# Graph message passing on one core: node sums kept in SBUF, and transposes interleaved with core matmuls

### What is the reference?

```python
ei = jnp.concatenate([x[src], edge_attr], axis=-1)          # 106250 x 320
core = jnp.maximum(ei @ W1 + b1, 0.0) @ W2 + b2
gate = jax.nn.sigmoid(ei @ Wg + bg)
agg = jax.ops.segment_sum(gate * core, dst, num_segments=x.shape[0])
out = agg + x
mu = jnp.mean(out, axis=-1, keepdims=True)
var = jnp.var(out, axis=-1, keepdims=True)
out = (out - mu) * jax.lax.rsqrt(var + EPS) * gamma + beta
x = _layernorm(x + out, axis=-1)
```

### Which lines change?

The node sums are kept in SBUF (`node_sum`, 50 blocks of 128 nodes). For each window SyncE moves two adjacent blocks into `part_sum`; VectorE adds the window sum to them, masked by row, and SyncE moves them back. ScalarE's copy of the sum and GpSimd's indirect DMA are gone; `dst_rel` becomes the node's row within its block plus one (zero where out of the window). In `row_cycle` all eight transposes of the HI half are issued beside core matmuls of LO, and the eight of LO beside core matmuls of HI; the front's last HI matmuls come after most of the core. VectorE starts on the first half of a quad's messages when its first PSUM bank is ready (`core_first`). The normalization reads the sums where they lie, and GpSimd adds beta to x.

```diff
 def row_cycle(ps, b, i, n):
...
+                if n != 3:
+                    pe.wait_ge(trans_lo_passed, ps * (QUADS - 4) + (b * RING + (i - 3)))
                 for k in range(4):
                     front_part(LO, p, 8 + k)
                     front_part(HI, p, k)
...
                 front_part(HI, p, 5).then_inc(h_ready, 1)
+                pe.wait_ge(c_seeded, q * 2 - 1)
                 for k in range(5):
                     segment_part(LO, o, 2 + k, j)
+                    core_part(HI, o, 0, k)
+                segment_part(LO, o, 7, j).then_inc(seg_done, 1)
+                core_part(HI, o, 0, 5)
+                pe.wait_ge(c_seeded, q * 2)
+                for k in range(5):
+                    core_part(LO, o, 1, k)
+                    core_part(HI, o, 0, 6 + k)
+                core_part(LO, o, 1, 5)
+                core_part(HI, o, 0, 11).then_inc(core0_passed, 1)
+                for k in range(5):
+                    core_part(LO, o, 1, 6 + k)
                     front_part(HI, p, 6 + k)
-                segment_part(LO, o, 7, j).then_inc(seg_done, 1)
+                core_part(LO, o, 1, 11).then_inc(core1_passed, 1)
                 front_part(HI, p, 11).then_inc(g_ready, 1)
-                pe.wait_ge(c_seeded, q * 2)
-                for k in range(11):
-                    core_part(LO, o, 0, k)
-                    core_part(HI, o, 1, k)
+                pe.wait_ge(core0_passed, passed)
+                core_part(LO, o, 0, 0)
                 pe.wait_ge(hlo_done, q * 2 + 2)
                 pe.wait_ge(gathered[ni], (ps * USES[ni] + nb) * 64 + 64)
-                core_part(LO, o, 0, 11)
-                core_part(HI, o, 1, 11).then_inc(core_passed, 1)
-                for k in range(4):
-                    transpose_part(LO, ni, 2 + k // 2, k % 2)
-                    mm = transpose_part(HI, ni, k // 2, k % 2)
-                mm.then_inc(trans_passed, 1)
-                pe.wait_ge(core_passed, ps * (QUADS - 4) + (b * RING + (i - 2)))
-                for k in range(11):
-                    core_part(LO, o, 1, k)
-                    core_part(HI, o, 0, k)
-                pe.wait_ge(trans_passed, ps * (QUADS - 4) + (b * RING + (i - 2)))
-                core_part(LO, o, 1, 11)
-                core_part(HI, o, 0, 11).then_inc(core_ready, 1)
-                for k in range(4):
-                    transpose_part(LO, ni, k // 2, k % 2)
-                    transpose_part(HI, ni, 2 + k // 2, k % 2)
+                for k in range(5):
+                    core_part(LO, o, 0, 1 + k)
+                    for u in range(k * 8 // 5, (k + 1) * 8 // 5):
+                        mm = transpose_part(HI, ni, u // 2, u % 2)
+                mm.then_inc(trans_hi_passed, 1)
+                pe.wait_ge(core1_passed, passed)
+                for k in range(5):
+                    core_part(LO, o, 0, 6 + k)
+                    core_part(HI, o, 1, k)
+                core_part(LO, o, 0, 11).then_inc(core_first, 1)
+                core_part(HI, o, 1, 5)
+                pe.wait_ge(trans_hi_passed, passed)
+                for k in range(5):
+                    core_part(HI, o, 1, 6 + k)
+                    for u in range(k * 8 // 5, (k + 1) * 8 // 5):
+                        mm = transpose_part(LO, ni, u // 2, u % 2)
+                mm.then_inc(trans_lo_passed, 1)
+                core_part(HI, o, 1, 11).then_inc(core_ready, 1)
...
 def message(q, p, first=False):
-                dve.wait_ge(core_ready, q + 1)
...
                 for half in range(2):
                     t = slice(half * 2, half * 2 + 2)
+                    dve.wait_ge((core_first, core_ready)[half], q + 1)
...
+            def add_sum(q, gc, g):
+                dve.wait_ge(seg_done, q + 1)
+                dve.wait_ge(part_loaded, gc * 16 + 16)
+                for i in range(2):
+                    last = nc.vector.scalar_tensor_tensor(out=part_sum[:, i, :], in0=ps_sum, scalar=sum_rows[:, i, bass.ds(g, 1)],
+                                                          in1=part_sum[:, i, :], op0=ALU.mult, op1=ALU.add)
+                last.then_inc(sum_added, 1)
...
 def dve_cycle(ps, b, i, n=RING, last=False):
...
                     msg_low(q - 2)
+                if n >= RING - 1 and i % QPG == QPG - 1:
+                    g = b * 2 + (i // QPG - 1)
+                    add_sum(q - QPG, ps * WINS + g, g)
...
 def _(sp):
...
+                for g in range(WINS):
+                    k = sp.value_load(sum_block[0:1, g:g + 1], min_val=0, max_val=NB - 2)
...
+                        sp.wait_ge(part_stored, ps * (16 * WINS) + 16 * g)
...
+                    sp.dma_start(part_sum[:], node_sum[:, bass.ds(k, 2), :]).then_inc(part_loaded, 16)
...
+                    sp.wait_ge(sum_added, ps * WINS + (g + 1))
...
+                    sp.dma_start(node_sum[:, bass.ds(k, 2), :], part_sum[:]).then_inc(part_stored, 16)
...
 def _(pool):
...
-                        add_sum(ps, (o - RING - 5) // QPG)
...
+                nc.gpsimd.tensor_tensor(v, v, beta_b[0:rows, None, :].to_broadcast([rows, R, H]), ALU.add).then_inc(n_xb_done, 1)
```

More of the change, by code:

```diff
@@ L50 @@
 NR = 3
-NS = 8
-TS = NS
+TS = 8
 NCHUNKS = N // (P * NR)
@@ L224, in gnn_program @@
         n_applied = sem("n_applied")
-        n_stored = [sem(f"n_stored{i}") for i in range(NS)]
+        n_stored = sem("n_stored")
         xT_v = xT.rearrange("(c p) n -> p c n", c=2)
@@ L231, in gnn_program @@
         STATS_AT = (10, 20, 24)
+        SUM_EARLY, SUM_STEP = 4, 4
+        SUM_LATE = range(SUM_EARLY * XC, N // P, SUM_STEP)
+        SUM_LOADS = SUM_EARLY + len(SUM_LATE) + 2
         def x_rows(c):
-            if c < NS:
+            if c < NXC:
                 return n_x[:, c]
-            i, half = (TAIL + (c - NS) // 2) % RING, (c - NS) % 2
-            return n_x_late[:, i, half * NR * H:(half + 1) * NR * H].rearrange("p (r h) -> p r h", h=H)
+            if c < NCHUNKS:
+                i, at = (TAIL + (c - NXC) // 2) % RING, (c - NXC) % 2 * NR * H
+                return n_x_late[:, i, at:at + NR * H].rearrange("p (r h) -> p r h", h=H)
+            i, at = (TAIL + RING - 1) % RING, 2 * NR * H
+            return n_x_late[:, i, at:at + H].rearrange("p (r h) -> p r h", h=H)
         def skewed(steps):
@@ L308, in _, with sum_start, sum_start_rest @@
                 sp.dma_start(b2_b[:, t, :], b2[None, :].to_broadcast([P, H])).then_inc(consts_loaded, 16)
[L310 to L319, removed]
+            def sum_start(first, last):
+                whole = min(last, N // P)
+                sp.dma_start(node_sum[:, first:whole, :], x[first * P:whole * P, :].rearrange("(k p) f -> p k f", p=P)).then_inc(
+                    node_sum_set, 16)
+            def sum_start_rest():
+                rest, split = N // P * P, NREST // 16 * 16
+                sp.wait_ge(consts_set, 1)
+                sp.dma_start(node_sum[0:split, N // P, :], x[rest:rest + split, :]).then_inc(node_sum_set, 16)
+                sp.dma_start(node_sum[split:NREST, N // P, :], x[rest + split:N, :]).then_inc(node_sum_set, 16)
             for t in range(NT):
@@ L329, in _ @@
                                  xT_v[:, :, (c + 2) * XN:(c + 2) * XN + n]).then_inc(x_loaded[c % 2], 16)
-                if tt == 5 and c + 1 < XCHUNKS:
-                    sum_start(c + 1)
+                if tt == 5 and c < SUM_EARLY:
+                    sum_start(c * XC, (c + 1) * XC)
                 sp.wait_ge(table_biased, t + 1)
@@ L337, in _, with load_ea, load_x, load_x_late @@
             sp.dma_start(beta_b[:], beta[None, :].to_broadcast([P, H])).then_inc(scales_loaded, 16)
+            def load_ea(g, h, n=QPG):
+                for a in range(2):
+                    sp.dma_start(ea_raw[a * DE:(a + 1) * DE, h, 0:n],
+                                 eaT[g * QPG:g * QPG + n, :, a * 2 * P:(a + 1) * 2 * P].rearrange(
+                                     "q d e -> d q e")).then_inc(ea_loaded[h], 16)
+            def load_x(c):
+                for rows, R, at in norm_parts(c):
+                    sp.dma_start(x_rows(c)[rows, 0:R, :], x[at, :].rearrange("(r p) f -> p r f", r=R)).then_inc(n_x_loaded[c], 16)
+            def load_x_late(ps, j):
+                sp.wait_ge(h_ready, ps * QUADS + (QUADS - RING + 1 + j))
+                waited()
+                sp.wait_ge(g_seeded, ps * QUADS + (QUADS - RING + 1 + j))
+                for c in range(NXC + 2 * j, NXC + 2 * j + 2):
+                    load_x(c)
+                if j == RING - 1:
+                    load_x(NC - 1)
+            def waited():
+                sp.sem_inc(sync_waited, 1)
+            for h in range(2):
+                load_ea(h, h)
+            for k, first in enumerate(SUM_LATE):
+                if k:
+                    sp.wait_ge(h_ready, k)
+                sum_start(first, first + SUM_STEP)
+            sum_start_rest()
             more = passes(sp)
@@ new lines, in _ @@
+                sp.wait_ge(windows_set, ps + 1)
```

(84 more changed lines are left out.)

160 lines of the change are left out of this document (81 added, 79 removed).

### Where does the old version spend its time?

One profiled execution on the slowest core, in us unless ns is written; L12 is line 12 of the kernel. 1 busy time (PEld: TensorE's weight loads), 2 busy tenths in 40 slices (PEclk: granted clock), 3 DMA queues, 4 the chain that ended last, 5 costly groups with the idle time before them and its releaser, 6 DMA issues.

```text
span 1453.7 us, 55031 instructions
## 1 busy us (share of the span) xinstructions
PE 1332.6 (92%) x21772; PEld 1313.9 (90%) x21772; DVE 1151.3 (79%) x2066; ACT 1143.4 (79%) x1721; POOL 1004.7 (69%) x912
## 2 busy tenths in 40 slices
PE   5969999999999999999999999999999999999500
PEld 4759999999999999999999999999999999999500
DVE  3537888888888888888888888888888888888897
ACT  2118888888888888888888888888888888888478
POOL 1447777777777777777777777777777777777100
PEclk9989999999999999999999999999999999999855
DMA  8987777777777777777777777777777777778544
GB/s 283 350 269 218 202 204 203 202 202 202 203 203 204 204 203 203 203 203 203 202 203 204 204 203 203 203 202 203 204 204 203 203 203 202 203 204 280 156 152 147
DMA packets 125304, 303.56 MB, mean 209 GB/s; under 512 B 19010, under 2 KB 57372, under 8 KB 125153
## 3 DMA queue, kind: packets, MB, share of 16 engines
q0 software_dynamic: 76640, 227.34, 57.8%
q1 hardware_dynamic: 48337, 75.53, 16.1%
q10 hardware_dynamic: 288, 0.26, 0.1%
HBM read 274.48 MB, written 34.97 MB: 213 GB/s over the span
## 4 chain that ended last, share of the span: by engine, by line
PE 90%; DVE 5%; DMA 3%; ACT 1%; issue 0%; POOL 0%; SPq 0%; DVEq 0%; ACTq 0%; POOLq 0%
PE ps_cb L663 42%; PE ps_sb L655 14%; PE ps_hb L647 11%; PE ps_gb L650 9%; PE ps_hb L637 7%; PE ps_hb L563 4%; DVE n_sum L947 1%; DVE n_sum L934 1%; DVE n_bn L910 1%; PE ps_cb L613 1%; DMA node_table<-n_sum 1%; DMA x_raw<-in_xT 1%; DMA node_sum<-win_sum,sum_idx 1%; DMA gat<-node_table,src_idx 0%; DVE n_x_late L979 0%
## 5 line engine op out<-in xcount | busy, mean ns | idle before, releaser
L1010 POOL DMA_INDIRECT gat<-node_table,src_idx x832 | 866.5, 1042 | 269.0 <-issue 251.7
L663 PE MATMUL ps_cb<-w_hi,h_hi 64*128 64x256 f32 x3264 | 501.6, 297 | 0.0
L663 PE MATMUL ps_cb<-w_hi,h_lo 64*128 64x256 f32 x3264 | 476.8, 282 | 0.0
L663 PE MATMUL ps_cb<-w_lo,h_hi 64*128 64x256 f32 x3264 | 470.5, 278 | 0.0
L655 PE MATMUL ps_sb<-m_hi,sel 64*128 64x256 f32 x1632 | 424.9, 291 | 0.0
L819 DVE TENSOR_TENSOR msg<-ps_cb,gate 128x512 f32<-128x512 f32 x416 | 267.9, 686 | 181.3 <-PE ps_cb L663 176.9
L655 PE MATMUL ps_sb<-m_lo,sel 64*128 64x256 f32 x1632 | 404.2, 278 | 0.0
L430 ACT ACTIVATE ps_cb<-b_b 128x512 f32<-128x512 f32 x416 | 248.7, 598 | 168.1 <-DVE msg L819 167.1
L663 PEld LDWEIGHTS ps_cb<-w_lo,h_hi 64*128 64x128 f32 x3264 | 317.4, 185 | 0.0
L663 PEld LDWEIGHTS ps_cb<-w_hi,h_lo 64*128 64x128 f32 x3264 | 317.0, 185 | 0.3
L850 DVE SCALAR_TENSOR_TENSOR h_lo<-ps_hb,h_hi 128x512 fp32r<-128x512 f32 x416 | 283.8, 685 | 41.4 <-ACT h_hi L435 37.5
(11 more groups left out here) (107 smaller groups left out, 2883.9 us busy)
## 6 DMA issues: line engine op xcount, KB each, us to landing
ea_raw<-in_eaT SPq DMA_DIRECT2D x138, 192.0 KB
gat<-node_table,src_idx POOLq DMA_INDIRECT x832
node_table<-n_sum SPq DMA_DIRECT2D x49, 256.0 KB, 6.7
n_sum<-node_sum SPq DMA_DIRECT2D x16, 384.0 KB, 3.7
out<-n_sum SPq DMA_DIRECT2D x16, 384.0 KB, 2.3
x_raw<-in_xT SPq DMA_DIRECT2D x6, 896.0 KB, 10.2
node_sum<-in_x SPq DMA_DIRECT2D x6, 896.0 KB
n_x<-in_x SPq DMA_DIRECT2D x8, 384.0 KB, 8.0
```

The source lines that it names most:

```text
L663: return nc.tensor.matmul(ps_c[:, bank * 2 + t, :], a[rows, p, bank, c, t * P:(t + 1) * P], w[rows, c, :], start=False, stop=(k == 11 and ...
L1010: nc.gpsimd.indirect_dma_start(gat[:, i, t, :], None, node_table, bass.IndirectOffsetOnAxis(ap=src_idx[:, col:col + 1], axis=0)).then_inc( ...
```

### How long did it take before?

| what | value |
|---|---|
| time of the profiled execution, and its span | 1455.73 us, 1453.7 us |
| TensorE matmuls busy | 1332.6 us (92%) |
| TensorE weight loads busy | 1313.9 us (90%) |
| VectorE busy | 1151.3 us (79%) |
| ScalarE busy | 1143.4 us (79%) |
| GpSimd busy | 1004.7 us (69%) |
| chain that ended last | TensorE 90%, VectorE 5%, DMA 3%, ScalarE 1% |
| mean granted TensorE clock | 0.964 |

### What was expected?

The prediction took TensorE to bound the main loop, busy 92% of the span. Its terms summed as 1455.6 - 30 + 7 - 9 + 3 = 1427 us, 8 times in 10 between 1402 and 1468 us.

### Did it help?

Run time stayed within half a per cent, up by 0.26%.

The changed kernel took 1460.42 us (median of 20 runs, 1457.44 to 1465.19), the kernel before 1456.15 us (20 runs); the ratio is 1.0026, 95% interval 1.0014 to 1.0038. So it is slightly slower, within 0.5%. The profiled execution took 1462.94 us with a span of 1461.1 us, 7.4 us over the span before.

The account below looks back on a forecast made before the run.

Parts of the forecast that it names:

- The transposes: TensorE main loop: sixteen transposes beside ten core matmuls of the other half, 0.15 us less a quad, about 30 us.
- the prediction's terms for the old quad: Main loop before: 44 matmul pairs, 5.15 us, and two blocks of eight transposes, 0.74 us, of 6.02 us a quad.
- The way to a slower kernel that the prediction feared: Main loop: transposes run in turn with the other half's matmuls, 0.28 us more a quad, 1484 us; slower in all 0.2.
- The wait for the sum on VectorE: Start of every third quad: TensorE waits 0.1 us for VectorE's two sums (0.75 us), 69 windows, 7 us back.
- Behind the loop: After the loop: HBM addition (3.91 us) and load (3.24 us) become one addition and one SBUF move, some 4 us less.
- Normalization and setup: Six beta additions leave VectorE's chain, 5 us less; the setup's extra index operations give back 3 us.

### Why the time came out slightly slower and not 2% faster

**The main cause.** The change has two parts that cancel. The new order of the TensorE instructions, put alone into the kernel before, made it 14.5 us faster (1441.9 against 1456.5 us, ratio 0.991). The node sums in SBUF, with beta on GpSimd, gave 18.5 us back. The prediction was 1427 us; 1460.4 us were measured. That lies inside its range, but by luck: the direction was wrong. Between the forecast and the profiled execution lie 36 us: about 16 are transposes that saved less, 10 stalls that the prediction didn't have, 7 the stage behind the loop, and 2 or 3 the normalization and the setup.

**The transposes: right direction, half the size.** The prediction let a quad lose 0.15 us: two blocks of transposes at 0.37 us, 0.74 in all, against five more pair slots of 0.117 us, 0.59 (a slot is the time from one pair of matmuls, one in each half, to the next). Measured: 0.07 us (6.03 to 5.95), 14.5 us of the kernel instead of 30. The step that failed is the price of the transposes in their new place. The prediction counted slots of the two halves together. But each half of the partitions is a list of its own: with the order changed so that one more core matmul had a partner, one slot less, the quad stayed at 5.96 us. In its own list a half pays 0.59 us for its eight transposes, the number of the prediction but for another reason, and then a restart: the matmul that follows the block is followed 0.22 us later instead of 0.12, also beside core matmuls of the other half. That makes 0.69 us a quad, not 0.59.

The pairs, too, start every 0.1197 us on average where they started every 0.1188, 0.04 us a quad. On the other side, the prediction's terms for the old quad, 5.15 and 0.74 us, make 5.89 of 6.02 us. Part of the rest was a gap of 0.06 us where the core began, and the new order has it no more. So the new order won about 0.05 us in the blocks and 0.06 in that gap, and lost 0.04 in the pairs. With the transposes of one half split into two blocks again the kernel took 1446.4 us, so having them in one block is worth 4.5 of the 14.5 us.

The Trainium skill, page TensorEngine Tiling (Array Packing), section Key Properties, says that tiles operate independently and can load weights and multiply in parallel. The trace agrees: a transpose of HI starts 0.09 us ahead of an LO matmul issued before it.

**The way to a slower kernel that the prediction feared** did not come: the transposes would run in turn with the other half's matmuls, not beside them, and the time would be 1484 us. LO's core matmuls started every 0.12 us beside HI's eight transposes. The sum for it was wrong too: ten slots that grow from 0.117 to 0.16 us add 0.43 us to the forecast quad, not 0.28, and the time would be 1515 us.

**The wait for the sum on VectorE: right.** TensorE was to wait for VectorE's additions at the start of a quad. The prediction gave 0.1 us on each of 69 windows, 7 us. The quads behind an addition take 6.06 us instead of 5.96, 7.1 us in all. The two additions take 0.87 us, not 0.75.

**Two stalls not foreseen, 10.3 us.** (1) The change put other work into SyncE's queue. SyncE now waits for all starting values of the node sums and only then loads the third edge group. VectorE waits 4.7 us for it and two quads take 6.4 us too long, part of it at a granted clock of 0.52. With that load issued first, 6 of the 6.4 us were gone. (2) GpSimd adds beta to four chunks while the loop still runs. VectorE's instructions with both inputs in SBUF then take 2 to 4 times as long (1.49 us instead of 0.41, 2.87 instead of 1.23), and one quad loses 3.9 us. With beta behind the loop that stall was gone.

**Why taking the stalls away did not help by itself.** With both stalls gone the loop ended 9.2 us earlier, but the kernel took 1463.9 us: GpSimd's additions then lay beside the start of the normalization, where VectorE's instructions with two inputs of 128x256 took up to 2.02 us instead of 0.48, and the normalization took 82.9 us instead of 73.0. With beta back on VectorE they took 0.48 us again and the kernel 1458.8 us.

So without either stall, and with nothing of GpSimd beside the normalization, the node sums in SBUF still cost 16.9 us against the new order alone (1441.9 us). In the profiled spans it is 17.6 us: 9.3 in the quads, most of it the wait for the sum, 5.9 between the loop and the statistics, 2.2 ahead of the loop. The old way through ScalarE, GpSimd and HBM cost TensorE no wait that shows: with it all quads took 5.95 us.

In the changed kernel with nothing else moved, a last store shortened from 7.4 to 2.3 us, by issuing x loads behind it, won 3.9 us and lost 4.8 to GpSimd.

The Trainium skill, page SBUF — State Buffer, section Who interferes with whom, says that a VectorE instruction with two SBUF inputs contends with a GpSimd instruction that reads SBUF, and one with a single SBUF input, outside the 2-port modes, does not. The traces agree: the statistics (one input) and the message product (one input in PSUM) kept their 0.41 and 0.69 us. Two kinds with one SBUF input were held up all the same, a cast of 128x256 (1.71 us instead of 0.29) and a tensor_scalar of 128x3 (1.53 instead of 0.14); whether they ran in a 2-port mode no run here shows.

**Behind the loop: wrong sign.** This is the second step that failed. The prediction set one scatter and one load (3.91 and 3.24 us) against one addition and one move of 3 us, 4 us less. It counted one move. The sums of the last two windows are ready soon after each other, and `part_sum` is a single buffer: store, load, add, store, one after the other, with six loads of x between them in SyncE's queue and the last store at 7.4 us among them. From the loop's last quad to the first statistics it is 28.4 us instead of 25.1, 3.3 more and not 4 less.

**Normalization and setup: nearly right.** Six additions less on VectorE were to save 5 us; the normalization takes 3.6 us less. Part of the rest went to GpSimd's last additions (the first three center-and-scale instructions take 2.01 us beside them, 1.27 without). The setup was to cost 3 us and costs 3.9, and in the three profiled executions without the node sums in SBUF (122.6 to 123.7 us to the first quad of `row_cycle`) against five with them (125.9 to 127.4) it is 3 to 4. What of it the index operations cost alone was not put to the test.

**What stays open.** The node sums in SBUF were not run with the old TensorE order, so their 18.5 us are the difference between two kernels with the new one. No single run isolates the 3 us or so that the chain of the last two windows costs by itself, and a second `part_sum` buffer was not tried. Why the pairs start every 0.1197 us and not every 0.1188 is not known.

### What carries over to other kernels?

Before an operation is moved to a queue or an engine that looks idle, list what comes behind it in that queue and what runs beside it on the other engine: here a load behind a wait (6.4 us) and additions on GpSimd beside VectorE (3.9 to 10 us) ate most of the 14.5 us saved on the busy engine. Ask first whether the old way cost the busy engine anything: the sums through HBM cost it no wait, the sums in SBUF 0.1 us every third quad. When work of two halves of the array is interleaved, add up each half's own list, with its restarts; in the one other pairing tried, what stood beside what counted for nothing. Put the two parts of a change to the test apart: one was worth 1% alone, and the sum hid it.

### What did the runs show of the hardware?

- The two row halves of TensorE ran out of the order of issue with respect to each other: the first HI transpose started 0.09 us ahead of an LO core matmul that was issued before it. With one slot less it was the first LO transpose, 0.11 us ahead of an HI core matmul.
- In a block, the transposes of 64x64 of one half started 0.03, 0.06 and then every 0.083 us after each other (four took 0.26 us up to the next matmul, eight 0.59), and each block cost 0.10 us more behind the first matmul after it.
- GpSimd's tensor_tensor on 128x768 stretched VectorE's instructions with two SBUF inputs from 0.48 to 2.02 us, about as long as one of GpSimd's own took beside them (1.98 us), and a cast of 128x256 from 0.29 to 1.71 us.
- After 2.3 us without matmuls the granted clock in the next 3.4 us was 0.53, and after 3.7 us without them, in the stall for the edges, it was 0.52 for 6.1 us. The quads lost 3.9 and 6.4 us, more than the pauses.
